# Attention and ternary feed-forward on one core: bias loads moved, two transposes swapped, weight scales and layer statistics placed elsewhere

## The chip, the cores and the metric

The kernel runs on one core of one Trainium2 chip. The metric is the device time of one execution in microseconds. A core has a matrix engine (TensorE, PE in the rows), VectorE (DVE), ScalarE (ACT), GpSimd (POOL) and a queue of transfers that SyncE (SP) issues. Each engine runs its own list of instructions in order and waits on semaphores where it needs another one's result.

## The reference

```python
def reference(x, ctx_512, Wc, bc, gate_w, gate_b, val_w, val_b, out_w, out_b):
    x = x + xattn(layernorm(x), ctx_512, ctx_512, Wc, bc)
    x = x + ffn(layernorm(x), gate_w, gate_b, val_w, val_b, out_w, out_b)
    return x

def xattn(q, k, v, Wc, bc):       # 16 heads of 32, in 4 groups that share k and v
    scores = einsum('bghsd,bgtd->bghst', qh, kh) / sqrt(32)
    out = einsum('bghst,bgtd->bghsd', softmax(scores), vh)
    return out.reshape(b, s, 512) @ Wc.T + bc

def bit_linear(x, w, b):          # 8-bit x by its row's peak, ternary w by the mean of |w|
    gamma_x = clip(max(abs(x), -1), 1e-5);  s = 127 / gamma_x
    gamma_w = clip(mean(abs(w)), 1e-5)
    x_q = clip(round(x * s), -128, 127) / s
    w_q = clip(round(w / gamma_w), -1, 1) * gamma_w
    return x_q @ w_q.T + b

def ffn(x, ...):                  # hidden width 2048
    return bit_linear(silu(bit_linear(x, gate_w, gate_b)) * bit_linear(x, val_w, val_b), out_w, out_b)
```

x is 32 x 128 x 512, ctx_512 is 32 x 128 x 128, all in float32.

## The kernel before

The 32 tiles of 128 rows go through two parts. The first does attention for all tiles and leaves the result in X, which stays on the chip; the second does the feed-forward. Each engine has a hand-written list; `straight(a, b, step)` writes out `step` for tiles a to b - 1, and `t.ahead(k)` is the tile k places on.

**Attention, step t.** TensorE makes the scores of tile t + 1 in two pairs of groups (`scores`, into S), the transposed scores of tile t (`turned_scores`, into ST) from which `less_maxima` subtracts the row maxima, the projection of tile t - 2 (`project`), the transposes of k and of the normed x of tile t + 2, the transpose of the maxima of tile t + 1 (`turn_m`, L590), and last the values and the softmax sums of tile t (`values`). VectorE turns and inverts the sums of tile t - 1 (`turn_den` L759, `invert_den`, `spread_rden`), takes the maxima of the first pair of t + 1 (L734), scales the output of t - 1 (`scale_o`), does the layer statistics of t + 3 (`ln_stats`: L723, L725, L727), the second maxima, their low part (`low_m`, L742 and L744), the residual of t - 2 (L783) and `place_m` (L751). ScalarE does the exponentials, copies k and q, and works on the weights. POOL does `low_o` (L326) and the rest of the norm (`ln`: L310, L311, L314, and L321, which adds the bias bc and raises bc_added). SP's step is load_x(t + 5), which waits for bc_added of tile t + 3, then load_k, load_v, the wait for the weights, and load_w(t + 2) (L207 to L209). X, k, v and w each have two buffers, as has the weight chunk w_in.

**Weights in the shadow of attention.** Chunk t of the three weight matrices is read in steps 0 to 15, where ScalarE sums |w| (`sum_abs`). The means are made from these sums at tile 16: VectorE reduces (`weights_totals`, L792), TensorE adds over the partitions (L623), VectorE makes gamma and its reciprocal (`weights_scales`, L796 and L798). In steps 16 to 31 the chunks are read a second time; ScalarE rounds the three parts (`round_w`, L434) and takes the signs (`signs`, L441, into tern, of which there is one buffer: it waits until the transposes of the chunk before have landed). SP turns tern into w_up and w_down with two DMA transposes (`turn_w`, L231 and L233).

**Between the parts.** The first tiles of the second part are prepared while attention ends. ScalarE's `unround_x` leaves the quantized x; SP turns it (`turn_x`, L262, into xqT). TensorE's `up(0, 0)` waits for that, `up(0, 1)` and the last projection follow, and `up(0, 2)` waits for all w_turned. VectorE's first `add_bias` waits for both biases (b_up, 1 MB each as broadcast over the partitions). The second part, from there to the end, has a fixed order of its own that the diff doesn't touch.

## Time and profile before

| | |
|---|---|
| median of 3 runs | 664.78 us (664.75 to 666.04) |
| profiled execution | 666.68 us, span of its instructions 664.9 us |
| TensorE busy | 624.4 us (94%), 4050 matmuls, granted clock 0.987 of full on average |
| VectorE busy | 544.5 us (82%) |
| ScalarE busy | 423.0 us (64%) |
| POOL busy | 394.1 us (59%) |
| DMA | 77.84 MB, 117 GB/s on average |
| chain that ended last | TensorE 65%, VectorE 21%, POOL 6%, DMA 3% |

The chain that ended last changes between TensorE and VectorE within each step, so a high busy share of TensorE doesn't say that it alone sets the time. What a change in one stretch is worth has to be read in that stretch, from who waits for whom. Times in the rows are microseconds from the span's start.

### The profile page before, as it was taken

The page shows a single profiled execution, that of the slowest core. Times are in us where ns is not written, and L with a number is a line of the kernel's source. Part 1 is how long each engine was busy: PE and PEld are TensorE (multiplying, and loading weights), DVE is VectorE, ACT ScalarE, POOL GpSimd, SP SyncE. Part 2 cuts the span into 40 slices and gives each one's busy share as a digit, 9 for nine tenths or more (in the row PEclk, how much of TensorE's full clock was granted, in tenths as well). Part 3 has the DMA queues.
Part 4 walks back from the last instruction along what each step waited for, and adds up shares of the span by engine and source line. Part 5 has one row for each costly group of instructions (what it writes and reads, how often), then busy time and mean ns, then how long its engine had stood idle before and what let it go on. Part 6 is the DMA issues. An engine that isn't in the chain of part 4 may idle for free.

```text
span 664.9 us, 11797 instructions
## 1 busy us (share of the span) xinstructions
PE 624.4 (94%) x4050; PEld 330.3 (50%) x4050; DVE 544.5 (82%) x1002; ACT 423.0 (64%) x618; POOL 394.1 (59%) x363
## 2 busy tenths in 40 slices
PE   3889999999899999995889999999999999999995
PEld 3556666665566666652434444444444444444441
DVE  2578888886888888862789999999999999999981
ACT  2466666665677777793467676676766767667551
POOL 4334444444444444430587878888778887787770
PEclk9999999999899999997999999999999999999997
DMA  6244544454477797755034453454444444444432
GB/s 223 74 123 127 160 142 142 114 158 134 123 179 174 175 214 184 155 130 166 25 73 93 96 88 80 94 90 95 88 81 94 89 96 87 80 100 87 92 79 79
DMA packets 156298, 77.84 MB, mean 117 GB/s; under 512 B 114256, under 2 KB 138832, under 8 KB 155984
## 3 DMA queue, kind: packets, MB, share of 16 engines
q1 hardware_dynamic: 155568, 75.79, 47.8%
q10 hardware_dynamic: 672, 1.31, 0.6%
q8 instruction: 32, 0.52, 0.3%
q14 instruction: 26, 0.21, 0.1%
HBM read 41.42 MB, written 8.39 MB: 75 GB/s over the span
## 4 chain that ended last, share of the span: by engine, by line
PE 65%; DVE 21%; POOL 6%; issue 3%; DMA 3%; ACT 1%; SPq 1%; POOLq 0%; DVEq 0%
DVE PT L864 6%; PE S L566 6%; DVE w_in L864 6%; PE ST L682 6%; PE S L682 6%; POOL h L358 6%; PE TD L682 5%; PE O L692 5%; PE Y L615 5%; PE O L600 5%; PE ST L576 5%; PE Y L692 4%; PE TD L605 4%; PE Y L617 4%; PE Y L616 4%; DVE peak_c L871 3%
## 5 line engine op out<-in xcount | busy, mean ns | idle before, releaser
L358 POOL TENSOR_TENSOR h<-PT,w_in 128x1024 f32<-128x1024 f32 x64 | 151.3, 2365 | 52.2 <-ACT PT L500 26.7
L506 ACT ACTIVATE h<-h,quant_h 128x1024 f32<-128x1024 f32 x64 | 70.1, 1141 | 103.2 <-DVE quant_h L888 103.2
L326 POOL TENSOR_TENSOR oL<-h,oH 128x512 fp32r<-128x512 f32 x32 | 41.2, 1287 | 143.9 <-ACT oH L418 143.9
L412 ACT ACTIVATE PT<-ST 128x1024 f32<-128x1024 f32 x64 | 65.7, 1026 | 82.4 <-PE ST L583 80.9
L871 DVE TENSOR_REDUCE peak_c<-h 128x1 f32<-128x1024 f32 x64 | 77.7, 1215 | 15.9 <-POOL h L358 15.6
L682 PE MATMUL S<-w_up,xqT 128*128 128x512 bf16 x344 | 83.0, 385 | 8.1 <-DMA xqT<-k_side 8.1
L734 DVE TENSOR_REDUCE m<-S 128x8 f32<-128x1024 f32 x64 | 77.2, 1207 | 7.8 <-PE S L566 7.8
L682 PE MATMUL ST<-w_up,xqT 128*128 128x512 bf16 x344 | 81.4, 380 | 1.8 <-DVE PT L864 1.7
L566 PE MATMUL S<-kT,qT 32*128 32x128 f32 x1024 | 78.7, 294 | 4.4 <-DVE m L734 3.6
L682 PE MATMUL TD<-w_up,xqT 128*128 128x512 bf16 x336 | 79.4, 379 | 3.1 <-DVE PT L864 3.1
L500 ACT ACTIVATE PT<-PT 128x1024 f32<-128x1024 f32 x64 | 67.1, 1049 | 17.9 <-DVE PT L864 14.9
L576 PE MATMUL ST<-qT,kT 32*128 32x512 f32 x256 | 74.8, 661 | 2.2 <-ACT PT L412 2.2
L566 PEld LDWEIGHTS S<-kT,qT 32*128 32x128 f32 x1024 | 66.0, 196 | 6.3 <-DVE m L734 5.2
L692 PE MATMUL O<-w_down,hT 128*128 128x512 bf16 x256 | 60.5, 391 | 4.6 <-DMA hT<-w_in 4.6
L682 PEld LDWEIGHTS S<-w_up,xqT 128*128 128x128 bf16 x344 | 33.5, 99 | 50.4 <-issue 10.2
L692 PE MATMUL Y<-w_down,hT 128*128 128x512 bf16 x256 | 57.9, 379 | 0.0
L615 PE MATMUL Y<-wcH,oH 128*128 128x512 f32 x128 | 56.9, 444 | 0.0
L682 PEld LDWEIGHTS ST<-w_up,xqT 128*128 128x128 bf16 x344 | 33.3, 98 | 43.6 <-DVE PT L864 4.9
L682 PEld LDWEIGHTS TD<-w_up,xqT 128*128 128x128 bf16 x336 | 32.4, 98 | 43.4 <-DVE PT L864 6.0
L617 PE MATMUL Y<-wcH,oL 128*128 128x512 f32 x128 | 50.8, 397 | 0.0
L616 PE MATMUL Y<-wcL,oH 128*128 128x512 f32 x128 | 50.5, 394 | 0.0
L759 DVE STREAM_TRANSPOSE den_t<-TD 128x512 f32<-128x512 f32 x32 | 22.9, 716 | 29.4 <-PE TD L605 29.4
(96 smaller groups left out, 1228.8 us busy)
## 6 DMA issues: line engine op xcount, KB each, us to landing
h<-in_x SPq DMA_DIRECT2D x32, 256.0 KB, 2.9
w_in<-in_L_ffn_gate_w SPq DMA_DIRECT2D x32, 256.0 KB, 3.2
w_in<-in_L_ffn_val_w SPq DMA_DIRECT2D x32, 256.0 KB, 3.4
w_in<-in_L_ffn_out_w SPq DMA_DIRECT2D x32, 256.0 KB, 4.0
out<-y_out SPq DMA_DIRECT2D x32, 256.0 KB, 2.2
k_side<-in_ctx SPq DMA_DIRECT2D x32, 64.0 KB, 3.0
v_in<-in_ctx SPq DMA_DIRECT2D x32, 64.0 KB, 3.2
X<-in_L_xattn_Wc ACTq DMA_DIRECT2D x1, 1024.0 KB, 7.0
```

Of the source, the lines that this page charges most:

```text
L358: pool.tensor_tensor(h[t.half][:, part, :], gate[:, part, :], val[:, part, :], ALU.mult).then_inc(h_ready, 1)
L506: act.activation(half_h, half_h, ACT.Identity, bias=ROUND, scale=quant_h[:, t.n % 4:t.n % 4 + 1]).then_inc(hr_ready, 1)
L566: last = pe.matmul(S[:, j, hd * P:(hd + 1) * P], qT[r, t.half, hd * P:(hd + 1) * P], kT[r, t.half, :], start=True, stop=True)
L576: pe.matmul(ST[:, j, :], kT[r, t.half, :], qT[r, t.half, :], start=True, stop=False)
L615: pe.matmul(Y[:], oH[:, t.half, part], wcH[:, hd, :], start=(hd == 0), stop=False)
L616: pe.matmul(Y[:], oH[:, t.half, part], wcL[:, hd, :], start=False, stop=False)
L617: last = pe.matmul(Y[:], oL[:, t.half, part], wcH[:, hd, :], start=False, stop=(hd == PER_GROUP - 1))
L682: last = pe.matmul(pairs[n % 3][:, c, :], xqT[:, t.half, k * P:(k + 1) * P], w_up[:, part, k, columns], start=(k == 0), stop=(k == KD - 1))
L692: last = pe.matmul(Y2[t.half][:], hT[:, t.half, k * P:(k + 1) * P], w_down[:, k, :], start=(k == 0), stop=(k == WCHUNKS - 1))
L734: dve.tensor_reduce(m.rearrange("p (g s) -> p g s", s=HD)[:, 2 * pair:2 * pair + 2, 0:PER_GROUP], S[:].rearrange("p j (h t) -> p j h t", t ...
L864: dve.scalar_tensor_tensor(out=to, in0=pairs[n % 3][:, :, :].rearrange("p c n -> p (c n)"), scalar=step_x[:, t.n % 4, part:part + 1], in1= ...
L871: dve.tensor_reduce(peak_c[:, t.n % 4, pair:pair + 1], h[t.half][:, 2 * pair:2 * pair + 2, :].rearrange("p c n -> p (c n)"), AX.X, ALU.max ...
```

## The change

Four edits. SP issues the two bias loads after its steps 20 and 23 instead of after step 31, and turns the first x before its step 31, which has no loads left but the last weight transposes. ScalarE's step 16 does its three roundings and the signs after the copies. VectorE makes the totals and the scales inside step 16, not ahead of it. And VectorE's step has `ln_stats` behind `low_m`, and `residual` behind `place_m`, in all steps.

```diff
--- before.py
+++ after.py
@@ -249,10 +249,11 @@
             straight(0, 2, first_pass)
             straight(2, 14, first_pass)
             straight(14, 16, between)
-            straight(16, 26, second_pass)
-            straight(26, 32, second_pass)
+            straight(16, 21, second_pass)
             sp.dma_start(b_up[:, 0, :], b_gate.unsqueeze(0).to_broadcast([P, HIDDEN])).then_inc(b_up_in, 16)
+            straight(21, 24, second_pass)
             sp.dma_start(b_up[:, 1, :], b_val.unsqueeze(0).to_broadcast([P, HIDDEN])).then_inc(b_up_in, 16)
+            straight(24, 31, second_pass)
 
             def turn_x(t):
 
@@ -280,6 +281,7 @@
                 turn_h(t, 1)
 
             straight(0, 1, turn_x)
+            straight(31, 32, second_pass)
             straight(-1, 0, step2)
             sp.wait_ge(wc_done, TILES)
             sp.dma_start(bo[:], b_out.unsqueeze(0).to_broadcast([P, D])).then_inc(bo_in, 16)
@@ -450,6 +452,16 @@
                 place_q(t.ahead(2))
                 sum_abs(t, 2)
 
+            def between(t):
+                exps(t, 0)
+                high_o(t.ahead(-1))
+                exps(t, 1)
+                place_k(t.ahead(2))
+                place_q(t.ahead(2))
+                for part in range(3):
+                    round_w(t, part)
+                signs(t)
+
             def second_pass(t):
                 exps(t, 0)
                 round_w(t, 0)
@@ -522,7 +534,8 @@
                 square(t.ahead(4))
                 silu(t.ahead(1), 1)
 
-            straight(16, 30, second_pass)
+            straight(16, 17, between)
+            straight(17, 30, second_pass)
             act.wait_ge(means_ready, 1)
             straight(0, 1, square)
             straight(30, 31, second_pass)
@@ -787,6 +800,9 @@
                 dve.wait_ge(wch_ready, hd + 1)
                 dve.tensor_tensor(wcL[:, hd, :], (O, Y)[hd % 2][:], wcH[:, hd, :].bitcast(fp32), ALU.subtract).then_inc(wc_placed, 1)
 
+            def nothing():
+                pass
+
             def weights_totals():
                 dve.wait_ge(w_used, WCHUNKS)
                 dve.tensor_reduce(w_tot[:], w_sum[:].rearrange("p (t m) -> p m t", m=3), AX.X, ALU.add).then_inc(tot_ready, 1)
@@ -798,17 +814,19 @@
                 dve.reciprocal(inv_gamma[:], gamma[:]).then_inc(gamma_ready, 1)
                 dve.wait_ge(gamma_ready, 1)
 
-            def step(t):
+            def step(t, totals=nothing, scales=nothing):
                 turn_den(t.ahead(-1))
                 invert_den(t.ahead(-1))
                 spread_rden(t.ahead(-1))
+                totals()
                 maxima(t.ahead(1), 1, 0)
                 scale_o(t.ahead(-1))
-                ln_stats(t.ahead(3))
+                scales()
                 maxima(t.ahead(1), 0, 1)
                 low_m(t.ahead(1))
+                ln_stats(t.ahead(3))
+                place_m(t.ahead(1))
                 residual(t.ahead(-2))
-                place_m(t.ahead(1))
 
             dve.wait_ge(ident_made, 1)
             dve.tensor_reduce(in_slot[:], ident[:].rearrange("p (g a h) -> p h a g", g=GROUPS, h=PER_GROUP)[:, :, 0:2, :], AX.XY, ALU.add).then_inc(slot_made, 1)
@@ -823,9 +841,8 @@
             for hd in range(PER_GROUP):
                 low_wc(hd)
             straight(0, 16, step)
-            weights_totals()
-            weights_scales()
-            straight(16, 30, step)
+            straight(16, 17, lambda t: step(t, weights_totals, weights_scales))
+            straight(17, 30, step)
 
             def ln2_variance(t):
                 if t.there():
```

VectorE, an ordinary attention step, from the first maxima on. In the rows h is the buffer that also holds the incoming x, rden and the scaled output; stats and var_eps belong to `ln_stats`, mh to `low_m`, X,x_sum is the residual and mT is `place_m`. Before:

```order
L734 TENSOR_REDUCE m<-S 128x2x4
L777 TENSOR_TENSOR h<-O,h 128x512
L723 BN_STATS stats<-h 128x6
L725 BN_AGGR mean_var<-stats 128x2
L727 TENSOR_SCALAR var_eps<-mean_var 128x1
L734 TENSOR_REDUCE m<-S 128x2x4
L742 CAST mh<-m 128x16
L744 TENSOR_TENSOR m<-m,mh 128x4x4
L783 SCALAR_TENSOR_TENSOR X,x_sum<-Y,X 128x512
L751 TENSOR_TENSOR mT<-TD,in_slot 128x512
```

After:

```order
L747 TENSOR_REDUCE m<-S 128x2x4
L790 TENSOR_TENSOR h<-O,h 128x512
L747 TENSOR_REDUCE m<-S 128x2x4
L755 CAST mh<-m 128x16
L757 TENSOR_TENSOR m<-m,mh 128x4x4
L736 BN_STATS stats<-h 128x6
L738 BN_AGGR mean_var<-stats 128x2
L740 TENSOR_SCALAR var_eps<-mean_var 128x1
L764 TENSOR_TENSOR mT<-TD,in_slot 128x512
L796 SCALAR_TENSOR_TENSOR X,x_sum<-Y,X 128x512
```

The three operations of `ln_stats` now stand behind both maxima and `low_m`, and `place_m` ahead of the residual. Nothing else of the step moved.

VectorE at tile 16, from the end of step 15 on; w_tot, gamma and inv_gamma are the totals and scales. Before:

```order
L792 TENSOR_REDUCE w_tot<-w_sum 128x3
L796 TENSOR_SCALAR gamma<-TD 128x3
L798 RECIPROCAL inv_gamma<-gamma 128x3
L759 STREAM_TRANSPOSE den_t<-TD 128x512
L764 RECIPROCAL rden<-den_t 128x16
L769 STREAM_TRANSPOSE h<-rden 128x512
L734 TENSOR_REDUCE m<-S 128x2x4
L777 TENSOR_TENSOR h<-O,h 128x512
```

After:

```order
L772 STREAM_TRANSPOSE den_t<-TD 128x512
L777 RECIPROCAL rden<-den_t 128x16
L782 STREAM_TRANSPOSE h<-rden 128x512
L808 TENSOR_REDUCE w_tot<-w_sum 128x3
L747 TENSOR_REDUCE m<-S 128x2x4
L790 TENSOR_TENSOR h<-O,h 128x512
L812 TENSOR_SCALAR gamma<-TD 128x3
L814 RECIPROCAL inv_gamma<-gamma 128x3
L747 TENSOR_REDUCE m<-S 128x2x4
```

The totals moved behind the turned and spread sums (den_t, rden), the scales between `scale_o` and the second maxima.

SP's queue, the last weight transposes (tern), the biases and the first two transposes of x (xqT). Before:

```order
L231 DMA_TRANSPOSE w_up<-tern 128x8x128
L233 DMA_TRANSPOSE w_down<-tern 128x4x128
L231 DMA_TRANSPOSE w_up<-tern 128x8x128
L233 DMA_TRANSPOSE w_down<-tern 128x4x128
L254 DMA b_up<-in_L_ffn_gate_b 128x2048
L255 DMA b_up<-in_L_ffn_val_b 128x2048
L262 DMA_TRANSPOSE xqT<-k_side 128x4x128 x2
```

After:

```order
L231 DMA_TRANSPOSE w_up<-tern 128x8x128
L233 DMA_TRANSPOSE w_down<-tern 128x4x128
L263 DMA_TRANSPOSE xqT<-k_side 128x4x128
L231 DMA_TRANSPOSE w_up<-tern 128x8x128
L233 DMA_TRANSPOSE w_down<-tern 128x4x128
L263 DMA_TRANSPOSE xqT<-k_side 128x4x128
```

And the place where the first bias now stands, behind the weight loads of step 20 (the second stands so behind those of step 23):

```order
L207 DMA w_in<-in_L_ffn_gate_w 128x512
L208 DMA w_in<-in_L_ffn_val_w 128x512
L209 DMA w_in<-in_L_ffn_out_w 128x4x128
L253 DMA b_up<-in_L_ffn_gate_b 128x2048
L193 DMA h<-in_x 128x512
L198 DMA k_side<-in_ctx 128x128
L203 DMA v_in<-in_ctx 128x128
```

The first transpose of x is ahead of the last pair of weight transposes, and the biases are some sixty rows earlier.

## Rows read from the trace of the kernel before

**Rows 1.** Timeline of VectorE, steps 28 and 29: start, duration, instruction, idle before.

```profile
268.38 0.72 DVE L759 STREAM_TRANSPOSE den_t<-TD 128x512 f32<-128x512 f32 x1 [0.91 <-PE TD L605]
...
271.76 0.67 DVE L723 BATCH_NORM_STATS2 stats<-h 128x6 f32<-128x512 f32 x1
...
272.87 1.23 DVE L734 TENSOR_REDUCE m<-S 128x8 f32<-128x1024 f32 x1
...
276.82 0.72 DVE L759 STREAM_TRANSPOSE den_t<-TD 128x512 f32<-128x512 f32 x1 [0.94 <-PE TD L605]
...
280.95 1.23 DVE L734 TENSOR_REDUCE m<-S 128x8 f32<-128x1024 f32 x1 [0.67 <-PE S L566]
...
282.42 0.18 DVE L744 TENSOR_TENSOR m<-m,mh 128x16 f32<-128x16 f32 x1
```

**Rows 2.** Waits, 0 to 300: engine, line, whom for, us, times, longest.

```profile
PEld TD L590 <- DVE m L744: 16.9, 31, 1.6
```

**Rows 3.** Timeline of TensorE, where steps 29 and 30 begin.

```profile
276.69 0.70 PE L576 MATMUL ST<-qT,kT 32*128 32x512 f32 x2
...
284.90 0.70 PE L576 MATMUL ST<-qT,kT 32*128 32x512 f32 x2
```

**Rows 4.** Timeline of VectorE, the start of steps 15, 16 and 17.

```profile
153.56 0.72 DVE L759 STREAM_TRANSPOSE den_t<-TD 128x512 f32<-128x512 f32 x1 [1.09 <-PE TD L605]
...
165.38 0.72 DVE L759 STREAM_TRANSPOSE den_t<-TD 128x512 f32<-128x512 f32 x1
...
175.13 0.72 DVE L759 STREAM_TRANSPOSE den_t<-TD 128x512 f32<-128x512 f32 x1 [0.69 <-PE TD L605]
```

**Rows 5.** Timeline of TensorE between the two parts.

```profile
312.30 3.57 PE L682 MATMUL S<-w_up,xqT 128*128 128x512 bf16 x8 [8.15 <-DMA xqT<-k_side]
...
317.37 0.58 PE L615 MATMUL Y<-wcH,oH 128*128 128x512 f32 x1
...
320.32 1.90 PE L682 MATMUL TD<-w_up,xqT 128*128 128x512 bf16 x8
322.06 1.89 PE L682 MATMUL S<-w_up,xqT 128*128 128x512 bf16 x8
```

**Rows 6.** Table by stretches (engine busy us, clock, DMA), the first 20 us after attention.

```profile
300.00:320.00 20.00, 11.85 (x51) 6.41 (x44) 6.94 (x16) 6.69 (x10) 3.33 (x4) 0.83 0.49 138
```

**Rows 7.** Timeline of SP's queue: issues in the second pass and between the parts.

```profile
189.73 0.43 SPq L209 DMA_DIRECT2D w_in<-in_L_ffn_out_w  x1
...
232.08 0.43 SPq L209 DMA_DIRECT2D w_in<-in_L_ffn_out_w  x1
...
304.68 3.99 SPq L262 DMA_TRANSPOSE xqT<-k_side  x2
```

**Rows 8.** Transfers of the whole span by line: KB each, median us to landing.

```profile
b_up<-in_L_ffn_gate_b SPq DMA_DIRECT2D x1, 1024.0 KB, 4.9
b_up<-in_L_ffn_val_b SPq DMA_DIRECT2D x1, 1024.0 KB, 7.4
...
xqT<-k_side SPq DMA_TRANSPOSE x32, 2.5
```

**Rows 9.** Timeline of ScalarE: roundings of tiles 19 and 24, first quantized x.

```profile
194.20 1.32 ACT L434 ACTIVATE w_in<-w_in,inv_gamma 128x512 f32<-128x512 f32 x2
...
236.43 1.32 ACT L434 ACTIVATE w_in<-w_in,inv_gamma 128x512 f32<-128x512 f32 x2
...
294.42 0.63 ACT L494 ACTIVATE k_side<-xn 128x512 bf16<-128x512 f32 x1
```

**Rows 10.** Timeline of POOL: ln in step 28, and the last oL.

```profile
273.83 0.20 POOL L310 TENSOR_SCALAR minus_mu<-mean_var 128x1 f32<-128x1 f32 x1
...
275.47 1.29 POOL L321 TENSOR_TENSOR X<-h,bc 128x512 f32<-128x512 f32 x1
...
304.49 1.27 POOL L326 TENSOR_TENSOR oL<-h,oH 128x512 fp32r<-128x512 f32 x1 [5.42 <-ACT oH L418]
```

**Rows 11.** Line L209 (loads of W_out's chunk): time from issue to landing.

```profile
DMA to landing us min/median/max: 3.4/4.0/6.6
```

## The prediction

> **What bounds the kernel now.** I read the table by stretches first, then the waits, then the timelines of one ordinary step. D(t) below is the start of VectorE's `turn_den` (L759) in step t of the attention part. Step 28 starts at 268.38 and step 29 at 276.82 [rows 1].
>
> An ordinary attention step lasts 8.44 us: 268.38 to 276.82 [rows 1]. Neither engine alone fills it. TensorE can't turn the maxima (L590) before VectorE has made them (L744), and this wait occurs 31 times, 16.9 us together, in the weight-load row [rows 2]. VectorE's part of the loop is `turn_den` to L744, and `ln_stats` lies inside it: 271.76 to 272.87, 1.11 us, ahead of the second maxima [rows 1]. The next step has no `ln_stats` (there is no tile left to load), and shows what happens without it. The second maxima start 4.13 after D instead of 4.49, now held by TensorE's scores (0.67 us idle); L744 ends 5.78 after D. TensorE's own step, from the first transposed scores to the next ones, is 8.21 us there: 276.69 to 284.90 [rows 3]. So 8.44 - 8.21 = 0.23 us of every full step is `ln_stats` on the path.
>
> At tile 16, where the weight scales are made, the step before lasts 165.38 - 153.56 = 11.82 us and the next 9.75 [rows 4]: 3.38 + 1.31 = 4.69 us above two ordinary ones.
>
> Between the parts TensorE does nothing for 8.15 us, until 312.30, waiting for the first transposed x [rows 5]. Its 11.85 us of work in 20, and a granted clock of 0.83, are in [rows 6]. SP issued that transpose only at 304.68, behind the last weight transposes and both bias loads [rows 7], and it landed 7.6 later; the usual one takes 2.5 [rows 8]. The first eight up-projection matmuls then take 3.57 us where later ones take 1.90 [rows 5]: the clock had fallen to its lower level (1.2 GHz) in the gap.
>
> **The first x transpose and the last weight's, swapped.** ACT has the first quantized x ready at 295.05 (294.42 + 0.63) [rows 9]. SP is then through with the transposes of tile 30's weights about 1 us later, with no bias behind it, so x lands by about 299, 5 us before TensorE wants it. TensorE's last projection ends at 312.30 - 8.15 = 304.15. Up-projections take 1.74 each at full clock (320.32 to 322.06), so two end at 307.6. The last projection needs oL, ready at 305.8 (304.49 + 1.27) [rows 10], and takes 2.95 (317.37 to 320.32) [rows 5]. The third up-projection then starts at 310.6 instead of 320.32: **9.7 us**. The swap puts the last weight transposes behind one transpose of x that is ready; the weights become ready only at about 301, so this costs nothing. Their landing is first wanted at 310.6. The second x transpose (x ready about 307) is wanted 3.5 us later still. The rest, up to 664.9, follows the third up-projection as now.
>
> **Scales in tile 16.** The totals are put behind `spread_rden`, the scales behind `scale_o`, so the trip to TensorE and back is covered by the maxima and `scale_o`. One reduce of 0.21 stays ahead of the first maxima; gamma and its reciprocal fall into the 0.67 that VectorE waits anyway. ScalarE's three roundings of tile 16 now stand together behind the copy of q; an ordinary step of the second pass holds the same operations, so they fit before the next exponentials. Saved: 4.69 - 0.21 = **4.5 us**.
>
> **VectorE's order in all steps.** In step 28 the work from the second maxima on takes 276.82 - 0.94 - 272.87 = 3.01. With `ln_stats` in it and the maxima at 4.13, VectorE's step is 4.13 + 3.01 + 1.11 = 8.25 at most; some 0.1 of that is the end of TensorE's projection, for which `residual` now waits and won't where it comes later. So VectorE needs about what TensorE does, 8.21, and the step is 8.21 to 8.25; I take 8.21 (the other end costs 0.04 in each of 28 steps, 1.1 us). `place_m` ahead of `residual` keeps its time. This gives 0.23 in 13 steps of the first pass (2 to 14), in steps 15 and 16, and in 12 of the second pass (17 to 28), before new waits. Step 1, longer for the same reason, gives about 0.3. First pass and tile 16's two steps: 0.3 + 15 x 0.23 = **3.8 us**.
>
> **What becomes late.** The statistics now come about 6.9 after D instead of 4.6. POOL's `ln` starts at 273.83, D + 5.45, once oL is out of the way, and its four operations end 2.93 later (275.47 + 1.29 = 276.76) [rows 10]. It will start at D + 6.95: 1.5 us later. SP's whole step is queued behind that, since load_x waits for bc_added, which L321 raises. Behind it stand k, v, two weight transposes and three weight loads. In the first pass SP's list has no transposes, and ScalarE wants a tile's weights just as long after, so I count nothing there. In the second pass the list is longer. The last load for tile 19 is issued at 189.73, and such a load lands 3.4 to 6.6 later, median 4.0 [rows 7, 11], so at 193.7; ScalarE rounds it at 194.20 [rows 9]: 0.5 to spare. For tile 24 it is 236.1 against 236.43: 0.3. With the shortest landing it is 1.1 and 0.9; since no rounding waits for w_in now, I take 0.9. The load is 1.5 later and its user 2 x 0.23 earlier: short by 1.5 + 0.46 - 0.9 = 1.1. The user's step s+2 makes step s+3 late (the copy of q stands behind the rounding, and L590 behind that), so the lateness is shared by three steps: 0.36 in each of the 11 steps that still load x (16 to 26), 3.9 us. Bounds: nothing, if the loads land sooner in a queue with longer pauses; with 0.3 to spare 11 x 0.55 = 6.1.
>
> **The biases.** Each is 1 MB. The landings 4.9 and 7.4 [rows 8] come from issues that follow at once, so a second MB takes 2.5 us more and the time of an issue, about 3.1 of the DMA queues, which the second pass now carries twice, behind the loads of steps 20 and 23. It delays the next SP step's transfers by 3.1 less what the queues idle between steps, about 1.1, so 2.0. A step that is late by 2.0 makes the next two loads timely and saves their 1.1, so I take 0.9 each, **1.8 us** (bounds: nothing, and 2 x 3.1 = 6.2). The wait of their user at the transition was in the 9.7.
>
> The second pass: 12 x 0.23 = 2.8 gained, 3.9 + 1.8 = 5.7 lost: **2.9 us longer**.
>
> **Sum.** 9.7 + 4.5 + 3.8 - 2.9 = 15.1 us. From the profiled execution's span 664.9 it gives 649.8, and from its own time, 666.68, 651.6. That execution is 1.9 above the median of the runs, 664.78, which so becomes 649.7; I say **649.6**.
>
> **A rule against the placing of the biases.** In [rows 7, 8] stands a transpose behind two megabytes that lands 7.6 us after its issue, 5.1 more than usual. The Trainium skill (DMA: Bandwidth & Descriptors, "Queues, rings and completion order") says that each DMA engine takes the descriptors of a ring in order. By that rule the trace agrees, and nothing behind a bias can pass it; charged in full, both would cost what rival two below says.
>
> **Rivals.**
> One, the second pass hides the later loads in part or wholly. For it: the shortest landings leave 1 us. Against it: that is still less than 1.5. With nothing lost it is 649.6 - 5.7 = 643.9, with half of it 646.8. Chance 0.12.
> Two, late loads and biases in full: a bias also holds back SP's weight transposes, `signs` waits for them (L441 stands behind the transposes of the tile before), and with it the next exponentials. For it: the transpose of x behind the biases [rows 7, 8]. Then 6.2 instead of 1.8: 654.0. Chance 0.22.
> Three, the transition gives less: ScalarE's table load or the second x transpose holds the chain instead. The gap of 8.15 would close but about 3 us of it return: 652.6. Against it: spare times of 3 us or more, as worked out. Chance 0.08.
> Four, slower. If each late load stays exposed in its own step instead of one in three, the 11 steps lose the full 1.5 + 0.46 each, 21.6, instead of 3.9, and the biases 6.2: 649.6 + 17.7 + 4.4 = 671.7. It decides from 16 us lost in SP's queue on. For it: SP issues eight transfers in each such step, one behind the other. Against it: a step made late gives the loads already under way that much more time. Chance 0.02.
> Five, nothing is gained within what a measurement can tell (0.2%, 1.3 us): both large terms would have to fail. 0.01.
> The forecast, 648 to 651.5, has 0.55.
>
> **How the numbers follow.** The range holds the forecast, the nearer part of rival one, rival three and rival two: 645.5 to 654.5. Faster by over 0.2%: 0.96; within: 0.02; slower: 0.02.
>
> **What would show it.** Right, if: steps of the first pass are 8.21 to 8.25 apart by L759, and the wait of L590 for L744 is nearly gone; no TensorE gap before the scales, and two steps of about 8.4 and 8.2 there; the first up-projection starts under 0.3 us after the last L617 and takes 1.9; SP's load_x comes 9.9 after D; in the second pass ScalarE's L434 group has idle time ended by w_in's DMA, of 1 us or so in several steps, and after the two biases `signs` waits for the transposes. Wrong, if VectorE's step becomes longer than TensorE's, if the second pass shows 8.21 throughout or more than 9 on average, or if another gap opens between 300 and 315.

## The result, and the profile after

The changed kernel takes 650.44 us (median of 4 runs, 646.53 to 652.38), the kernel before 665.19 beside it (4 runs): ratio 0.977, 95% interval [0.974, 0.98], 14.75 us less. The prediction was 649.6, 645.5 to 654.5.

The profiled execution of the changed kernel is the fastest of its four: 646.53 us, span 644.7. That of before had 666.68 and 664.9. The 20.2 us between the spans are therefore more than the 14.75 between the medians, and the table by stages has to show where the surplus lies. D(t) is again the start of VectorE's `turn_den` in step t; the stages are read from the timelines of VectorE and, for the third up-projection, of TensorE. They are taken from starts before rounding, so some differ by 0.01 from what the rows shown give.

| stage, us | before | after | less | predicted |
|---|---|---|---|---|
| start to D(1) | 34.68 | 30.12 | 4.57 | 0 |
| D(1) to D(15) | 118.88 | 115.14 | 3.74 | 3.3 |
| D(15) to D(17), tile 16 | 21.56 | 16.56 | 5.00 | 5.0 |
| D(17) to D(29), second pass | 101.70 | 104.39 | -2.69 | -2.9 |
| D(29) to the third up-projection | 43.49 | 33.49 | 10.00 | 9.7 |
| from there to the end | 344.6 | 345.0 | -0.4 | 0 |

Without the first line the span is 15.6 us shorter, against 15.1 predicted. I don't count the first line as the change's. The kernel called x last below has the changed kernel's code up to tile 16, and its D(1) lies at 34.55, nearly where it lay before. That the change has no share in the start is not shown, though: in the profiles here the four kernels with VectorE's old order have D(1) at 32.82 to 34.68, the nine with the new order (without the warm-up) at 30.11 to 34.55. In the start TensorE's matmuls of one kind come in two durations, and the step from one to the other falls at another moment in each execution. TensorE's groups between 24 and 33 us of the kernel before, and then of the one after (busy, mean ns of one, idle before):

```profile
L576 PE MATMUL ST<-qT,kT 32*128 32x512 f32 x6 | 3.1, 1110 | 1.1 <-ACT PT L412 1.1
```

```profile
L589 PE MATMUL ST<-qT,kT 32*128 32x512 f32 x12 | 3.4, 640 | 2.2 <-ACT PT L414 2.2
```

The same transposed scores take 1110 ns in the one and 640 in the other. The table by stretches gives a granted clock of 1.00 for both, so it doesn't show this; that the longer duration is TensorE's lower level (1.2 GHz) and the shorter its full one (2.4) is my reading, from the factor of 1.7 and from the 3.57 and 1.90 of [rows 5]. The profile of the warm-up experiment, below, records a low clock and the longer duration in one stretch.

An ordinary step of the first pass on VectorE, which answers to [rows 1] (start, duration, instruction, idle before):

```profile
95.93 0.72 DVE L772 STREAM_TRANSPOSE den_t<-TD 128x512 f32<-128x512 f32 x1
...
98.71 0.68 DVE L790 TENSOR_TENSOR h<-O,h 128x512 f32<-128x512 f32 x1
100.05 1.23 DVE L747 TENSOR_REDUCE m<-S 128x8 f32<-128x1024 f32 x1 [0.66 <-PE S L579]
...
101.61 0.69 DVE L736 BATCH_NORM_STATS2 stats<-h 128x6 f32<-128x512 f32 x1
...
104.14 0.72 DVE L772 STREAM_TRANSPOSE den_t<-TD 128x512 f32<-128x512 f32 x1
```

The step is 104.14 - 95.93 = 8.21. The second maxima start 4.12 after D (4.13 was forecast from the step without statistics), `ln_stats` stands behind them, and VectorE now waits 0.66 for TensorE's scores.

Waits in the first 300 us (whom for: us in total, times, longest), which answer to [rows 2]:

```profile
DVE m L747 <- PE S L579: 26.4, 34, 2.2
...
PEld TD L603 <- DVE m L757: 13.3, 31, 1.4
ACT tern L443 <- DMA w_down<-tern: 11.7, 11, 3.1
ACT w_in L436 <- DMA w_in<-in_L_ffn_out_w: 5.3, 5, 1.8
```

The old wait of L590 on L744, 16.9 us, is not gone: 13.3 remain, now on the later L757. But it is a wait of the weight loader, which runs ahead of the matmuls; VectorE waits on its side 26.4 us for scores, so TensorE sets the step. Before, VectorE's wait was:

```profile
DVE m L734 <- PE S L566: 7.8, 7, 2.2
```

The last two rows are nearly new: ScalarE waits for transfers of the second pass. Before, `signs` waited 1.7 us in two places, and the roundings never.

Tile 16 on VectorE, the answer to [rows 4]:

```profile
145.26 0.72 DVE L772 STREAM_TRANSPOSE den_t<-TD 128x512 f32<-128x512 f32 x1
153.48 0.72 DVE L772 STREAM_TRANSPOSE den_t<-TD 128x512 f32<-128x512 f32 x1
...
161.81 0.72 DVE L772 STREAM_TRANSPOSE den_t<-TD 128x512 f32<-128x512 f32 x1
```

Steps of 8.22 and 8.33 instead of 11.82 and 9.75.

The transition on TensorE, the answer to [rows 5]:

```profile
293.26 0.39 PE L630 MATMUL Y<-wcH,oL 128*128 128x512 f32 x1
293.71 1.67 PE L695 MATMUL S<-w_up,xqT 128*128 128x512 bf16 x7
...
296.76 0.58 PE L628 MATMUL Y<-wcH,oH 128*128 128x512 f32 x1
...
299.70 1.90 PE L695 MATMUL TD<-w_up,xqT 128*128 128x512 bf16 x8
```

and SP's queue there, the answer to [rows 7]:

```profile
284.96 1.26 SPq L263 DMA_TRANSPOSE xqT<-k_side  x1
290.64 1.23 SPq L231 DMA_TRANSPOSE w_up<-tern  x1
291.91 1.29 SPq L233 DMA_TRANSPOSE w_down<-tern  x1
296.87 1.19 SPq L263 DMA_TRANSPOSE xqT<-k_side  x1
```

The first x transpose is issued at 284.96, ahead of the last weights', and TensorE goes from projection to up-projection without a gap. The first one takes 1.67, not 3.57 (seven matmuls in its record and eight in the other: 0.24 us each against 0.45). The first 20 us after attention in the table by stretches, the answer to [rows 6] (busy us by engine, granted clock, DMA share, GB/s):

```profile
293.00:313.00 20.00, 17.53 (x79) 8.77 (x80) 16.33 (x35) 11.51 (x16) 11.13 (x10) 1.00 0.15 35
```

17.53 us of TensorE's work in 20 instead of 11.85, at a granted clock of 1.00 instead of 0.83: without the gap the granted clock doesn't fall here.

The price stands in the second pass. Three engines around D(20) = 186.74, the end of ScalarE's signs, SP's issues, and what follows:

```profile
185.57 1.49 ACT L443 ACTIVATE tern<-w_in 128x1536 bf16<-128x1536 f32 x1 [0.58 <-DMA w_down<-tern]
...
190.24 1.34 ACT L436 ACTIVATE w_in<-w_in,inv_gamma 128x512 f32<-128x512 f32 x2 [1.21 <-DMA w_in<-in_L_ffn_out_w]
```

```profile
185.14 0.43 SPq L209 DMA_DIRECT2D w_in<-in_L_ffn_out_w  x1
188.68 0.33 SPq L193 DMA_DIRECT2D h<-in_x  x1
...
190.56 1.24 SPq L231 DMA_TRANSPOSE w_up<-tern  x1
...
194.30 0.44 SPq L209 DMA_DIRECT2D w_in<-in_L_ffn_out_w  x1
```

```profile
193.80 0.30 PE L603 MATMUL TD<-ident,m 128*128 128x128 f32 x1 [0.86 <-ACT qT L408]
```

Read it as a chain. The signs are ready at 185.57 + 1.49 = 187.06, but their transposes are issued only at 190.56: load_x heads SP's list and waits for bc_added until 188.68. The weight load of 185.14, pushed back in the same way one step earlier, lands late, and ScalarE's rounding waits 1.21 for it. The copy of q stands behind the rounding, and TensorE waits 0.86 for that copy. This step lasts 9.28 (D(21) is at 196.02) instead of 8.22.

There is a second path from the late rounding to TensorE, through POOL. ScalarE's oH stands behind the rounding too, POOL's `low_o` (L328) waits for oH, and the last operation of VectorE's `low_m`, which makes the maxima that L603 turns, ends only when POOL's operation does:

```profile
192.33 1.15 DVE L757 TENSOR_TENSOR m<-m,mh 128x16 f32<-128x16 f32 x1
```

```profile
192.17 1.28 POOL L328 TENSOR_TENSOR oL<-h,oH 128x512 fp32r<-128x512 f32 x1 [3.52 <-ACT oH L420]
```

L757 takes 0.17 in an ordinary step. Here it takes 1.15 and ends at 193.48, 0.03 after POOL's L328; q is there at 193.65, so that either would have held TensorE. The same stretch of L755 or L757, to 0.52 to 1.26 us, stands in steps 19, 20, 22, 25 and 26, each time ending 0.03 or 0.04 after L328. In steps 22 (9.18 us) and 25 (8.84), L603's wait of 0.76 and 0.43 is put down to L757 and not to the copy of q. What the two engines share there, no run isolates.

### The profile page after: what moved, and what is told of

It reads as the page before. It is cut to its first block, busy times and chain, and to the rows that moved or that the text cites. A ratio compares the mean times of both kernels' runs of the same rounds, so it can differ in the third digit from the quotient of the medians.

```text
span 644.7 us, 11765 instructions
## 1 busy us (share of the span) xinstructions
PE 609.3 (95%) x4019; PEld 325.7 (51%) x4050; DVE 548.4 (85%) x1002; ACT 421.8 (65%) x618; POOL 394.9 (61%) x363
## 4 chain that ended last, share of the span: by engine, by line
PE 51%; DVE 3%; DMA 2%; ACT 2%; POOL 1%; issue 1%; SPq 1%; POOLq 0%; ACTq 0%
PE ST L695 11%; PE S L695 11%; PE TD L695 10%; PE O L705 9%; PE Y L705 8%; DMA w_in<-in_L_ffn_out_w 1%; DVE PT L881 1%; POOL h L360 1%; DVE w_in L881 1%; DVE peak_c L888 1%; DMA hT<-w_in 1%; DMA w_up<-tern 0%; PE Y L628 0%; ACT PT L414 0%; PE S L579 0%
## 5 line engine op out<-in xcount | busy, mean ns | idle before, releaser
L747 DVE TENSOR_REDUCE m<-S 128x8 f32<-128x1024 f32 x64 | 77.2, 1207 | 26.4 <-PE S L579 26.4
L328 POOL TENSOR_TENSOR oL<-h,oH 128x512 fp32r<-128x512 f32 x32 | 41.2, 1289 | 87.8 <-ACT oH L420 87.8
L695 PE MATMUL S<-w_up,xqT 128*128 128x512 bf16 x336 | 80.4, 379 | 0.4
L579 PE MATMUL S<-kT,qT 32*128 32x128 f32 x1024 | 76.6, 289 | 2.1 <-DVE m L747 1.3
L589 PE MATMUL ST<-qT,kT 32*128 32x512 f32 x256 | 72.7, 644 | 3.2 <-ACT PT L414 3.2
L579 PEld LDWEIGHTS S<-kT,qT 32*128 32x128 f32 x1024 | 64.3, 192 | 3.5 <-DVE m L747 2.3
L596 PE MATMUL ST<-mT,ones_r 32*128 32x512 f32 x128 | 45.2, 701 | 0.0
```

The lines of the kernel that those rows point to most:

```text
L579: last = pe.matmul(S[:, j, hd * P:(hd + 1) * P], qT[r, t.half, hd * P:(hd + 1) * P], kT[r, t.half, :], start=True, stop=True)
L589: pe.matmul(ST[:, j, :], kT[r, t.half, :], qT[r, t.half, :], start=True, stop=False)
L695: last = pe.matmul(pairs[n % 3][:, c, :], xqT[:, t.half, k * P:(k + 1) * P], w_up[:, part, k, columns], start=(k == 0), stop=(k == KD - 1))
L747: dve.tensor_reduce(m.rearrange("p (g s) -> p g s", s=HD)[:, 2 * pair:2 * pair + 2, 0:PER_GROUP], S[:].rearrange("p j (h t) -> p j h t", t ...
```

## The experiments

The edits of the diff were run apart, and then the two suspected costs of the second pass (late loads, biases) were taken away one by one. Each ratio is to the kernel before of the same chip (665.04 to 665.22 us).

### Only VectorE's order

```diff
-                ln_stats(t.ahead(3))
                 maxima(t.ahead(1), 0, 1)
                 low_m(t.ahead(1))
-                residual(t.ahead(-2))
+                ln_stats(t.ahead(3))
                 place_m(t.ahead(1))
+                residual(t.ahead(-2))
```

> The kernel before with VectorE's new order in every step (layer statistics behind low_m, place_m ahead of the residual) and nothing else of the change. Theory (statistics off the path, weight loads of the second pass 1.5 us later and short by about 1.1): first-pass steps 8.22 us apart instead of 8.44, 3.5 us gained up to tile 16, and 17 to 28 together about 1 us longer than before, because ScalarE's rounding waits for w_in in several steps: 662 us in all. Rival (the later loads stay hidden): 8.22 in the second pass too, 658.7 us.

Measured: 662.24 us (12 runs, 660.54 to 667.08), 0.9958 [0.9936, 0.9981]. In its profile D(1) to D(15) takes 115.15, as in the whole change (before 118.88), D(15) to D(17) 22.83 (before 21.56), D(17) to D(29) 102.95 (before 101.70), and the transition 43.34. The order alone gives its 3.7 us in the first pass and loses 1.3 each at tile 16 and in the second pass; the loss at tile 16 has no explanation here. With the last two stages that makes 1.5 us behind the start, against 3.0 by the medians: half of this median gain is not accounted for by the stages behind the start, and its profile had D(1) at 30.51. Late loads thus cost with both biases still at the end: 102.95 against the 98.7 of the steps without stalls (below), 4.2 us.

### Only SP's queue, and of it only the biases

```diff
-            straight(16, 26, second_pass)
-            straight(26, 32, second_pass)
+            straight(16, 21, second_pass)
...
+            straight(21, 24, second_pass)
...
+            straight(24, 31, second_pass)
...
             straight(0, 1, turn_x)
+            straight(31, 32, second_pass)
```

> The kernel before with SP's two edits only (biases behind steps 20 and 23, first x transpose ahead of the last weight transposes). Theory: the gap of 8.15 us and the slow clock behind it are gone, 9.8 us; each bias makes the next loads 2.0 later, of which 0.9 was to spare, so 2.2 us come back: 657.6. Rival (ring order, each megabyte in full): 3.1 - 0.9 each, 659.8. Second rival (the biases cost nothing while loads are early): 655.4.

The biases alone: the last line is left out, and the third stretch goes to 32.

> The kernel before with only the two bias loads moved into the second pass; the first x transpose stays behind the last weight transposes. Theory: the second pass as before (101.7 us from step 17 to 29; the kernel with both queue edits showed that the biases cost it nothing while the loads are early), TensorE waits 2.4 us for x instead of 8.15 and its clock stays up: 7.6 us gained, 657.6. Rival (the swap is needed): under 3 us gained.

Measured: both edits 656.6 us (654.73 to 658.27), 0.9859 [0.9831, 0.9886]; the biases alone 658.63 (657.46 to 660.93), 0.9904 [0.9882, 0.9926]. The transition falls from 43.49 to 33.37 with both, and to 35.57 with the biases alone. TensorE's first up-projection, with both and then with the biases alone:

```profile
303.63 1.67 PE L684 MATMUL S<-w_up,xqT 128*128 128x512 bf16 x7
```

```profile
307.16 1.67 PE L683 MATMUL S<-w_up,xqT 128*128 128x512 bf16 x7 [2.21 <-DMA xqT<-k_side]
```

So of the 10.1 us some 7.9 come from taking two megabytes out of x's way, and 2.2 from the swap, which removes a wait of 2.21. Up to the transition the two kernels are the same, yet the second pass took 101.69 in the first and 104.56 in the second profile. What the biases cost there differs between executions by nearly 3 us; one profile doesn't measure it.

### Only tile 16

```diff
                 spread_rden(t.ahead(-1))
+                totals()
                 maxima(t.ahead(1), 1, 0)
                 scale_o(t.ahead(-1))
+                scales()
                 ln_stats(t.ahead(3))
...
-            weights_totals()
-            weights_scales()
-            straight(16, 30, step)
+            straight(16, 17, lambda t: step(t, weights_totals, weights_scales))
+            straight(17, 30, step)
```

with ScalarE's `between` as in the change.

> The kernel before with the weight totals and scales inside VectorE's step 16 and ScalarE's step 16 as in the change, the layer statistics staying ahead of the second maxima. Theory: the two steps at tile 16 last 17.1 us together instead of 21.6, the rest as before: 660.7 us. Rival (the rounding of tile 16, now behind the copies, makes its transposes and the next loads late): 2 us of it come back in the steps after.

Measured: 659.93 us (658.4 to 663.49), 0.9918 [0.9887, 0.9948]. VectorE:

```profile
151.49 0.72 DVE L770 STREAM_TRANSPOSE den_t<-TD 128x512 f32<-128x512 f32 x1 [1.09 <-PE TD L616]
159.94 0.72 DVE L770 STREAM_TRANSPOSE den_t<-TD 128x512 f32<-128x512 f32 x1 [0.91 <-PE TD L616]
168.92 0.72 DVE L770 STREAM_TRANSPOSE den_t<-TD 128x512 f32<-128x512 f32 x1 [1.09 <-PE TD L616]
```

The two steps take 8.45 and 8.98: 17.43 instead of 21.56, 4.1 less. With the new order they take 16.56, 0.87 less again.

### The change without the swap

```diff
-            straight(24, 31, second_pass)
+            straight(24, 32, second_pass)
...
-            straight(31, 32, second_pass)
```

> The changed kernel with the first x transpose put back behind the last weight transposes (biases stay early). Theory: x is issued about 2.6 us behind the ready weights instead of 6 us ahead, lands about 2 us after TensorE's last projection, so TensorE waits 2 us: 2 us above the changed kernel, 652.4. Then three quarters of the transition's 9.7 belong to the biases and one quarter to the swap. Rival (the swap is what removes the gap): 6 us or more above it.

Measured: 653.36 us (650.45 to 653.52), 0.9799 [0.9771, 0.9827]. The transition takes 35.84 instead of 33.49, and the wait for x is back:

```profile
299.86 1.67 PE L694 MATMUL S<-w_up,xqT 128*128 128x512 bf16 x7 [2.41 <-DMA xqT<-k_side]
```

In the changed kernel too the swap is worth 2.4 us. Up to D(29) this kernel is the changed one, and its second pass took 104.64.

### The change once more, and x last in SP's list

> The changed kernel once more, for its spread (its four runs lay 5.9 us apart, those of the kernel before 1.3) and for a second profile. Theory: 650.4 in the median; the parts of the profiled span that differ between two executions are the start (when TensorE's clock rises) and the second pass (which loads come late), while steps of the first pass and the transition repeat within 0.2 us. Rival: the whole spread is in the start.

Measured: 649.17 us (647.71 to 651.65), 0.9765 [0.9742, 0.9788]. Second pass 106.62, 2.2 more than in the first profile of the same kernel; the transition again 33.49.

```diff
             def second_pass(t):
-                loads(t, t.n + 2 - WCHUNKS, turn_w)
+                load_k(t.ahead(4))
+                load_v(t.ahead(2))
+                turn_w(t)
+                if t.ahead(2).there():
+                    load_w(t.ahead(2), t.n + 2 - WCHUNKS)
+                load_x(t.ahead(5))
```

> The changed kernel with load_x put behind load_w in SP's list in the second pass, so that weights no longer wait for bc_added. Theory (late weight loads hold the second pass): ScalarE's roundings wait for nothing, steps 17 to 28 go to 8.22 to 8.3 each, about 5 us less than the changed kernel, 645.5. Rival (the transposes, the biases and the copies hold it, not the loads): within 1 us of the changed kernel.

Measured: 643.31 us (642.43 to 645.93), 0.9679 [0.9655, 0.9702]. The first and the last D of the second pass, and what is left of ScalarE's waits for the weights:

```profile
166.68 0.72 DVE L777 STREAM_TRANSPOSE den_t<-TD 128x512 f32<-128x512 f32 x1
...
265.44 0.72 DVE L777 STREAM_TRANSPOSE den_t<-TD 128x512 f32<-128x512 f32 x1
```

```profile
ACT tern L448 <- DMA w_down<-tern: 1.5, 1, 1.5
```

The second pass takes 98.76, twelve steps of 8.22 to 8.25, and the waits of 11.7 and 5.3 us have shrunk to 1.5. Statistics, VectorE's order and both biases are where they were; only load_x, for which nobody is in a hurry, no longer stands ahead of what ScalarE waits for. This settles that the second pass became longer through SP's list. Late loads and biases together cost 104.39 - 98.76 = 5.6 us in one execution of the change and 7.9 in the other (5.9 in the kernel without the swap).

### The biases elsewhere

Behind the last weight transposes, at the end of attention (second pass without them):

```diff
             straight(31, 32, second_pass)
+            sp.dma_start(b_up[:, 0, :], ...)
+            sp.dma_start(b_up[:, 1, :], ...)
```

> The changed kernel with both biases put back to the end, behind the first x transpose and the last weight transposes. Theory: x is on time, but the biases land at the time they did before, so VectorE's first add_bias is some 5.5 us late and the residual behind it 3.5 us; the second pass gets back about 2 us: 652 us. If the second pass gets back nothing, the biases cost nothing there and it is 654.

Measured: 652.01 us (648.34 to 656.65), 0.9809 [0.9774, 0.9845]. Second pass 104.56. The transition takes 33.49, as in the change: the first x is ahead of the last weights and of both biases here, and that alone is enough for it. The end after the third up-projection takes 350.0 instead of 345.0, and VectorE's waits name the reason:

```profile
DVE PT L879 <- DMA b_up<-in_L_ffn_val_b: 5.5, 1, 5.5
```

Moved into the first pass, behind its steps 5 and 9, instead:

> The changed kernel with the two biases behind steps 5 and 9, in the first pass, load_x where the changed kernel has it. Theory (late loads alone make the second pass long, and the biases add nothing because a late step has time to spare): steps 17 to 28 take 104.5 us again, and 649.5 to 650 in all. Rival (as predicted, 0.9 us for each bias): 102.7 us there and 648.

Measured: 646.81 us (646.34 to 648.0), 0.9727 [0.9704, 0.975]; second pass 103.59. By the profiles the change without biases in the second pass takes 104.56 and 103.59 there, with them 104.39, 106.62 and (without the swap) 104.64: 1.1 us apart in the mean, and the changed kernel's own two profiles differ by 2.2, so this is not shown. By the medians (650.44 and 649.17 with, 646.81 without) it is 2.4 to 3.6, the start included. ScalarE's waits for the weight transposes show that a bias holds them back. The changed kernel's longest two, 1.62 and 3.06 us, stand in the steps behind the two biases (the next is 1.29); in the two kernels without biases there none is over 1.02. All six kernels here with the biases in the second pass and load_x first in the list have a wait of 1.4 to 3.1 us in both these places (steps 22 and 25), those with VectorE's old order too. It need not cost anything: the queue edits alone had 1.43 and 1.66 there in a second pass of 101.69. In the timeline of ScalarE of the changed kernel:

```profile
213.29 1.49 ACT L443 ACTIVATE tern<-w_in 128x1536 bf16<-128x1536 f32 x1 [1.62 <-DMA w_down<-tern]
...
240.03 1.48 ACT L443 ACTIVATE tern<-w_in 128x1536 bf16<-128x1536 f32 x1 [3.06 <-DMA w_down<-tern]
```

Both moves, x last and the biases in the first pass:

> The changed kernel with load_x behind load_w in the second pass and the two biases moved on into the first pass, behind steps 5 and 9. Theory: in the first pass the DMA queues idle about half the time, so the biases cost nothing there: equal to the kernel with x last alone if biases cost nothing there, up to 2 us less if they still cost something: 644 to 645.5.

Measured: 641.25 us (640.32 to 642.14), 0.9639 [0.9618, 0.966]. Second pass 98.72 against 98.76 with the biases in it: where the weights have time to spare, the biases cost nothing there.

### The statistics early again, in the second pass only

```diff
-            straight(17, 30, step)
+            straight(17, 30, step_old)    # ln_stats ahead of the scales and the second maxima
```

> The changed kernel with the layer statistics back ahead of the second maxima in VectorE's steps 17 to 29 only. Theory (the new order costs the second pass more, through late loads, than the shorter step gives): steps 17 to 28 take 101.7 us as before the change, against 104.4 to 106.6 in the changed kernel's two profiles: 646.5 to 647 in all. Rival (the biases do it): no better than the changed kernel, 650.

Measured: 644.69 us (644.43 to 649.11), 0.9707 [0.968, 0.9735]. Second pass 103.06, eight of its steps at 8.44 or 8.45. A loop that is 0.23 slower but hands x on earlier beats the change by the median. ScalarE still waits 7.7 and 1.8 us for the two kinds of transfer, so some lateness comes from the biases. By the medians it is 4.5 to 5.8 us better, by the second pass only 1.3 to 3.6; the rest is not assigned.

In this run `place_m` stays ahead of the residual, and the undisturbed steps take what they took before the change (8.44). So the 0.23 comes from moving `ln_stats`, not from the swap of `place_m` and `residual`.

### A warm-up on TensorE

Ahead of the first steps, 80 matmuls of 128x128 into a part of the PSUM that is overwritten, whose results nobody reads; x last and the biases in the first pass as above.

```diff
             pe.wait_ge(ident_made, 2)
+            warm(48)      # pe.matmul(O[:, 0:P], ident_b[:], ident_b[:], start=True, stop=True)
...
+            warm(10)
             straight(0, 1, lambda t: scores(t, 1, 0))
+            warm(6)
             straight(0, 1, lambda t: scores(t, 0, 1))
+            warm(16)
```

> The kernel with load_x last in the second pass and biases in the first, and besides 80 small matmuls on the identity into a bank that nothing uses yet, while TensorE waits for the first tiles (48 before its first work, 32 around the first scores). Their results are never read. Theory (the start differs by 4.4 us between executions because TensorE's clock rises at 23 us in some and at 33 to 36 in others): with work from 2 us on the clock is up before 15 us, step 1 of VectorE begins at 30 or earlier in every execution: 1 to 3 us less than the kernel without them in the median, and less spread. Rival (what differs is the landing of the first loads): no gain, spread as before.

Measured: 636.8 us (635.81 to 640.23), 0.9587 [0.956, 0.9614], the best kernel here: 4.45 us below the same without warm-up, more than expected. The smaller spread that was expected did not come: its five runs lie 4.4 us apart, those without warm-up 1.8. D(1) is at 27.83, against 30.20. TensorE's groups in the first 23 us, without the warm-up and with it:

```profile
L570 PE MATMUL TD<-ident,xn 128*128 128x128 f32 x8 | 2.1, 421 | 0.0
L593 PE MATMUL ST<-qT,kT 32*128 32x512 f32 x4 | 1.7, 944 | 0.0
```

```profile
L593 PE MATMUL ST<-qT,kT 32*128 32x512 f32 x8 | 2.3, 640 | 1.1 <-ACT PT L418 1.1
L570 PE MATMUL TD<-ident,xn 128*128 128x128 f32 x8 | 1.7, 345 | 0.0
```

The first transposed scores now run at the shorter duration. This profile also holds the link between duration and clock. Two microseconds of it, in the table by stretches and in TensorE's groups:

```profile
13.00:15.00 2.00, 2.00 (x19) 2.00 (x18) 1.93 (x4) 0.07 (x1) 0.00 (x0) 0.50 0.95 290
```

```profile
L570 PE MATMUL TD<-ident,xn 128*128 128x128 f32 x2 | 0.6, 418 | 0.0
```

At a granted clock of 0.50 (1.2 GHz) the transposes of the normed x take 418 ns. Before 12 us they take 272 in this profile at a granted clock of 1.00, and 421 without the warm-up, where the table says 1.00 as well. So the long durations of the start are those of the lower level, and the table does not show it there.

Between the profiles 2.4 us differ in the start, but their times only by 0.6 (640.32 and 639.76): the stage from the third up-projection to the end is 1.8 us longer in the one with the warm-up (346.2 against 344.4). Where the 4.45 us of the medians come from is therefore only in part shown. That without the warm-up some executions start as late as 34.55 (x last) would explain more of it.

## Why the prediction was right

The total is right to 0.8 us (650.44 against 649.6), and not mainly by chance: all five stages behind the start came out within 0.5 us of their terms. Some luck is in it. The second pass is a sum of two terms that were sized less well; it lost 2.7 in this execution and 4.9 in the repetition, so that the stages behind the start gave 15.6 and then 14.5 us against 15.1. The start, put at nothing, was 4.6 shorter, and the stage after the third up-projection, also put at nothing, varies by 2.4 us between the profiles (343.8 to 346.2).

**The first x transpose and the last weight's, swapped.** 9.7 forecast, 10.0 measured, and its reason holds: no gap, first up-projection at full clock, spare time for the second x. The bold words credit the swap, but the 10 us have two ways to come about. With the biases early and no swap 7.9 of it comes, and the swap adds 2.2 to 2.4. With the biases at the very end and x ahead of them and of the last weights (the first run under "The biases elsewhere") the transition is just as short, 33.49; what the early biases buy then is their own user's 5.5 us. So x has to stand ahead of the megabytes, and for the last 2.2 us ahead of the last weights too.

**Scales in tile 16.** 4.5 forecast for the scales, and 4.1 measured when made alone; with the order's share at that place 5.0 of 5.0. In the old order 0.35 more than the 0.21 of the reduce stays on the path; in the new one only 16.56 - 2 x 8.22 = 0.12 is left in all.

**VectorE's order in all steps.** 8.21 to 8.25 forecast, 8.21 measured; the first pass gained 3.74 where 0.3 + 13 x 0.23 = 3.3 stood. TensorE sets the step, as read from the one step that has no statistics. That the wait of L590 would be nearly gone was wrong: 16.9 became 13.3. I had taken the idle time of the weight loader for idle time of TensorE. The sign to look at was VectorE's own wait for the scores. That `ln_stats` is what stood in the way is shown by the run with the statistics early again: 8.44 with nothing else of the order undone.

**What becomes late.** 3.9 forecast. Measured without biases: 4.2 (VectorE's order alone), 4.8 and 5.8 (the change with the biases elsewhere, less 98.76), so about 5, mis-sized by 1 us. The mechanism begins as forecast: bc_added later (load_x is issued 206.06 - 196.02 = 10.04 after D(21); 9.9 was forecast), load_x at the head of SP's list, weights late, rounding late. From the rounding on the forecast had one path, the copy of q and L603. It holds in steps 20 and 28 (waits of 0.86 and 1.44). In steps 22 and 25 it is POOL's `low_o` and the stretched operations of `low_m`, and in step 26 the exponentials, behind a `signs` that waited 3.06 (rival two's path): TensorE's L589 waits 0.94 for them. Two more things were missing. Two thirds of ScalarE's new waits (11.7 of 17.0 us, where 1.7 were there before) are those of `signs` for the weight transposes, which stand behind x in the same list; I gave that to rival two and to the biases. And the assumption that a stall is shared by three steps leaves out that a stalled step can make its own statistics late: they start 193.41 - 186.74 = 6.67 after D in the stalled step shown, and 5.68 in an ordinary one. All of this 0.99 is the stretched L757 (1.15 for 0.17), since the second maxima start 4.12 after D in both. The next load_x is then issued 11.00 after D(20), not 10.04, and the loads behind it are later still. That is read from the timeline; no run isolates it.

**The biases.** 1.8 forecast. Measured: nothing with timely weights (98.76 against 98.72) and in one profile with the old order (101.69), but 2.9 in another of the same list, 1.1 by the stages and 2.4 to 3.6 by the medians in the changed kernel. 1.8 lies within this, and I can't narrow it further. The Trainium skill (DMA: Bandwidth & Descriptors, "Queues, rings and completion order") says that each DMA engine takes a ring's descriptors in order. The waits of 1.4 to 3.1 us behind the two biases agree with it. The same section of the Trainium skill says that a later descriptor may finish its write before an earlier one, so the prediction's "nothing behind a bias can pass it" says more than the page does. No run shows the full price of 6.2 us being paid.

**The rivals.** Rival one (nothing is lost) is what x last makes of the kernel: it measured 643.31, where rival one stood at 643.9. So 5.7 for late loads and biases together is near what their removal gave (7.1 and 5.9 by the medians of the change's two batches). Rival two (654.0) is right about `signs`, in step 26 about the exponentials too, and wrong about the price. Three is excluded by the transition (10.0 us less), four and five by the total.

## What to carry to other kernels

Where two engines form a loop, look for one step without the suspected operation; here its length (8.21) was what the others reached. Before an operation is moved behind the loop's critical part, follow what it feeds to the head of the next in-order queue: here 0.23 us a step was gained on VectorE and as much or more was lost in SP's list, because the least urgent load stood first. Order an in-order list by who waits soonest, put the load that waits for a slow producer last, and keep megabytes that are wanted much later away from a hand-over between two parts, but not so late that their own user waits.

## What the hardware showed that was not expected

The start of one and the same program is not reproducible. The change, its repetition and x last are equal up to tile 16, and their D(1) lay at 30.12, 30.20 and 34.55 us. What goes with it is the moment at which TensorE's matmuls become short, seen in transposed scores of 1110 ns or 640 ns between 24 and 33 us. It moves a run by up to 4.4 us, nearly a third of this change, so two profiles are only compared stage by stage, never by their spans. What decides the moment was not found; work on TensorE ahead of the first scores (80 matmuls that nobody reads) brought it forward. The stage after the third up-projection varies as well, 343.8 to 346.2 us in thirteen profiles (the one with the biases late left out).

The same list of transfers (queue edits with and without the swap, equal up to step 31) cost 101.69 and 104.56 us in the second pass. My reading is that where transfers have less than 1 us to spare, the landing times alone make such a difference; where they have time to spare (x last, three profiles) the stage repeats to 0.04 us.

A tiny VectorE operation can last seven times as long when it meets one of POOL's. L755 and L757 (128x16) take 0.17 us in every ordinary step and up to 1.26 when POOL's L328 (128x512) has just begun, ending 0.03 to 0.04 after it. A delay on ScalarE that moves POOL's operation thus reaches TensorE through VectorE.
